# The convolution's sequence array with a channel's 64 chunks side by side

**Trace summary.** How to read it: one execution, slowest core, us unless ns; L and a number is a source line. 1 busy time by engine, 2 the same in 40 slices (tenths; PEclk the granted TensorE clock), 3 DMA queues, 4 the chain that set the end, 5 groups by cost and what they waited for, 6 DMA issues and landing times. The chain is left out here.

```text
span 2118.2 us, 29454 instructions; the slowest of 8 cores (2069.0 to 2118.2 us)
## 1 busy us (share of the span) xinstructions
PE 1715.5 (81%) x9579; PEld 1326.4 (63%) x9579; DVE 1419.9 (67%) x3329; ACT 1028.1 (49%) x2020; POOL 759.4 (36%) x954
## 2 busy tenths in 40 slices
PE   4996778944989899958999999999999952765666
PEld 3875556733766665646777777777777731554444
DVE  5887881499949492036667677776666637876867
ACT  5886665945989976753333333333333211220211
POOL 1334443254424251004333444433334411331525
PEclk9997769976999955559999999999999975887788
DMA  3225554223867688862111111111110019999992
GB/s 86 76 74 121 130 131 114 86 71 79 191 163 193 163 186 177 188 197 69 40 41 40 42 51 49 51 49 40 41 35 21 11 33 200 231 245 180 248 252 87
DMA packets 245720, 237.54 MB, mean 112 GB/s; under 512 B 19064, under 2 KB 180088, under 8 KB 245568
## 3 DMA queue, kind: packets, MB, share of 16 engines
q1 hardware_dynamic: 207344, 215.02, 41.0%
q10 hardware_dynamic: 37072, 18.28, 3.1%
q0 software_dynamic: 1152, 2.36, 0.5%
HBM read 199.42 MB, written 36.17 MB: 111 GB/s over the span
## 5 line engine op out<-in xcount | busy, mean ns | idle before, releaser
L1348 POOL TENSOR_TENSOR rstdc<-varc,minus_half 128x1 f32<-128x1 f32 x192 | 153.3, 798 | 523.9 <-DVE varc L1212 523.9
L853 ACT ACTIVATE carry<-states 32x126 f32<-32x126 f32 x512 | 222.6, 435 | 56.1 <-POOL states L954 49.0
L1685 DVE SCALAR_TENSOR_TENSOR mixed<-expert,gate,mixed 128x512 f32<-128x512 f32 x224 | 194.8, 915 | 52.9 <-DMA expert<-in_TW1T 52.2
L67 PE MATMUL zp<-g_hi,gw_hi 128*128 128x512 f32 x512 | 207.2, 405 | 21.4 <-DVE gw_lo L1311 21.4
L775 PE MATMUL yp<-pg_out,carry 128*128 128x128 f32 x512 | 166.7, 419 | 64.8 <-ACT carry L853 64.8
L67 PE MATMUL zp<-g_hi,gw_lo 128*128 128x512 f32 x512 | 203.2, 397 | 0.0
L67 PE MATMUL zp<-g_lo,gw_hi 128*128 128x512 f32 x512 | 203.1, 397 | 0.0
L775 PEld LDWEIGHTS yp<-pg_out,carry 128*128 128x128 f32 x512 | 103.7, 253 | 118.5 <-ACT carry L853 65.8
L770 PE MATMUL yp<-taps,u 128*64 128x128 f32 x1024 | 166.9, 415 | 0.0
L1157 ACT ACTIVATE hp<-hp,gate_bias 128x512 f32<-128x512 f32 x64 | 42.4, 663 | 254.6 <-PE hp L67 254.6
L911 DVE TENSOR_TENSOR scan_a<-scan_same,states 128x64 f32<-128x64 f32 x248 | 75.1, 303 | 123.1 <-ACT states L809 114.7
(11 more groups left out here) (229 smaller groups left out, 4682.7 us busy)
## 6 DMA issues: line engine op xcount, KB each, us to landing
taps<-kernel_d SPq DMA_DIRECT2D x128, 256.0 KB, 4.7
expert<-in_TW1T SPq DMA_DIRECT2D x128, 256.0 KB, 11.0
expert<-in_TW2T SPq DMA_DIRECT2D x128, 256.0 KB, 7.0
x_t<-in_x_rev SPq DMA_DIRECT2D x64, 256.0 KB, 2.8
pg_in<-powers_d SPq DMA_DIRECT2D x128, 128.0 KB, 3.7
pg_out<-powers_d SPq DMA_DIRECT2D x128, 128.0 KB, 3.3
y_d<-y_s ACTq DMA_DIRECT2D x64, 256.0 KB, 3.5
y_t<-y_d SPq DMA_DIRECT2D x64, 256.0 KB, 3.3
```

Of the source, the lines that this page charges most:

```text
L67: done = nc.tensor.matmul(out_, a, b, start=(first and k == 0 and m == 0), stop=(last and k == pairs - 1 and m == 2))
L853: last = nc.scalar.activation(carry[to:to + N, n % CR, :, q // 2, q % 2, 1:CH], states[N * q:N * q + N, b % XR, 1:CH, m, g:g + PAIR].rearr ...
L1348: nc.gpsimd.tensor_tensor(rstdc[:, which, i], varc[:, which, i], s.minus_half[:, :], ALU.pow).then_inc(root[which], 1)
L1685: nc.vector.scalar_tensor_tensor(mixed[:, n % 4], expert[:, a % RING], gate[:, e:e + 1], base_w[:, r] if e == 0 else mixed[:, n % 4], ALU. ...
```

**Old kernel.**

- time, median of 3 runs (lowest, highest): 2138.54 us (2128.95, 2201.12)
- span of the profiled execution, slowest core: 2118.2 us
- spans of the 8 cores: 2069.0 to 2118.2 us
- TensorE matmuls busy: 1715.5 us (81%)
- VectorE busy: 1419.9 us (67%)
- ScalarE busy: 1028.1 us (49%)
- GpSimd busy: 759.4 us (36%)

**Reference program.**

```python
x = x + _layernorm(_L0_attn_ref(_layernorm(x), ...))     # L = 8192, D = 512
x = x + _layernorm(_L0_ffn_ref(_layernorm(x), ...))
# _L0_attn_ref:
x_in = x @ in_W.T + in_b
u = jnp.swapaxes(x_in, 1, 2)
dt = jnp.exp(log_dt)
A = (-jnp.exp(log_A_real) + 1j * A_imag)
dtA = A * dt[:, None]
K = jnp.exp(dtA[:, :, None] * jnp.arange(Lseq))
Ceff = Cc * (jnp.exp(dtA) - 1.0) / A
k = 2.0 * jnp.einsum('hn,hnl->hl', Ceff, K).real
y = irfft(rfft(u, n=2 * Lseq) * rfft(k, n=2 * Lseq))[..., :Lseq]   # causal convolution
y = y + u * D_skip[:, None]
```

**Change tried.**

`u` becomes [128 positions, 512 channels, 64 chunks]. The store of a chunk's projection writes with a step of 64 elements, and the two matmuls of the convolution that read a channel read 64 neighbouring elements. The setup's scratch, which lay in the end of `u`, goes into the buffers in which the powers are built later (`pw`, `pw_tmp`, `pq`, `pq_tmp`) and a small array of its own; some pieces share a place. The constraint that the setup must end before the chunks reach its scratch falls away. The cut diff:

```diff
-        room = u[:, :, :].rearrange("p c d -> p (c d)")
-        took = [CH * D - 14 * POW * G - D - P]
-        setup_chunk = took[0] // D
...
+        pw_flat = pw[:, :, :, :, :].rearrange("p s g m j -> p (s g m j)")
+        early, wide, late = taker(pw_flat), taker(pw_flat), taker(pw_flat)
+        beside = taker(pw_tmp[:, :, :, :].rearrange("p g m j -> p (g m j)"))
+        pq_wide = taker(pq[:, :, :, :].rearrange("p g m j -> p (g m j)"))
+        pq_beside = taker(pq_tmp[:, :, :].rearrange("p g j -> p (g j)"))
+        kept = sb("kept", [P, 3, G])
+        in_bias, ones_stage = early(1, D)[:, 0], early(1, P)[:, 0]
+        w_stage = early(KD, D)
+        la_dt = beside(2, G)
+        a_im = kept[:, 2:3]
+        c_ri = pq_beside(2, G)
...
-                assert done[0] + 1 <= setup_chunk, (done[0], setup_chunk)
-
...
-                        nc.scalar.activation(u[:, c], up[:, c % 2, :], ACT.Copy).then_inc(u_stored, 1)
+                        nc.scalar.activation(u[:, :, c], up[:, c % 2, :], ACT.Copy).then_inc(u_stored, 1)
...
                                 last = nc.tensor.matmul(xp[rows, n % 2, at:at + CH], v[:, n % 2, j, q // 2, of:of + N],
-                                                        u[:, :, (n * PAIR + j) * Q + q],
+                                                        u[:, (n * PAIR + j) * Q + q, :],
                                                         start=True, stop=True, skip_group_check=True)
...
-                                nc.tensor.matmul(yp[CH * h:CH * h + CH, n % YR, j, pair], u[:, :, g * Q + q],
+                                nc.tensor.matmul(yp[CH * h:CH * h + CH, n % YR, j, pair], u[:, g * Q + q, :],
                                                  taps[:, r, q], start=True, stop=False, skip_group_check=True)
...
-            u = sb("u", [P, CH, D])
+            u = sb("u", [P, D, CH])
```

More of the change, by code:

```diff
@@ L126, in project_and_powers, with taker, take @@
         SETUP_SHARE = 12 * G
-        room = u[:, :, :].rearrange("p c d -> p (c d)")
-        took = [CH * D - 14 * POW * G - D - P]
-        setup_chunk = took[0] // D
[L133 to L147, removed]
+        def taker(room):
+            taken = [0]
+            def take(*shape, dt=F32):
+                n = math.prod(shape)
+                t = room[:, taken[0]:taken[0] + n]
+                taken[0] += n
+                if dt is not F32:
+                    t = t.bitcast(dt)
+                names = "abc"[:len(shape)]
+                return t.rearrange(f"p ({' '.join(names)}) -> p {' '.join(names)}",
+                                   **dict(zip(names, shape)))
+            return take
+        pw_flat = pw[:, :, :, :, :].rearrange("p s g m j -> p (s g m j)")
[9 more added lines that the diff above has]
+        c_ri = pq_beside(2, G)
         WIDE = (POW, G)
@@ L358, in exp_of @@
                     link(nc.vector.scalar_tensor_tensor(dst, p, 1.0, e_int.bitcast(F32), ALU.add, ALU.mult), size)
[L361 to L364, removed]
+                two = [early(2, G) for _ in range(3)]
+                two_i = early(2, G, dt=I32)
+                exp_of(kept[:, 0:2], la_dt, two[0], two[1], two[2], two_i, 2 * G)
+                minus_a, dt_ = kept[:, 0], kept[:, 1]
                 dve.wait_ge(w_split, 1)
@@ L376, in _ @@
                 work[0] = 0
-                re_k, ph_k = take(*WIDE), take(*WIDE)
+                re_k, ph_k, r_, p_ = (wide(*WIDE) for _ in range(4))
+                k_ = pq_wide(*WIDE)
                 link(nc.vector.scalar_tensor_tensor(re_k[:, 0], minus_a, -1.0, dt_, ALU.mult, ALU.mult))
@@ L382, in _ @@
                     link(nc.vector.tensor_scalar(re_k[:, k], re_k[:, 0], float(2 ** k), None, ALU.mult))
-                ang, trn = take(1, G)[:, 0], take(1, G)[:, 0]
+                ang, trn = beside(1, G)[:, 0], beside(1, G)[:, 0]
                 link(nc.vector.tensor_tensor(ang, a_im[:, 0], dt_, ALU.mult))
@@ L396, in _ @@
                     link(nc.vector.tensor_tensor(ph_k[:, k], ang, trn, ALU.subtract))
[L398 to L403, removed]
+                mag = r_
+                exp_of(mag, re_k, r_, p_, k_, k_.bitcast(I32), POW * G)
+                half, sq = ph_k, p_
                 sin_h, cos_h = k_, re_k
@@ L428, in _ @@
                 wr, wi = w_pow[:, 0, 0], w_pow[:, 1, 0]
-                den, t, qr, qi, cr, ci, wm = (take(1, G)[:, 0] for _ in range(7))
+                den, t, qr, qi, cr, ci, wm = (late(1, G)[:, 0] for _ in range(7))
                 link(nc.vector.tensor_tensor(den, minus_a, minus_a, ALU.mult))
```

**Estimate beforehand.** The convolution was taken as bounded by the order scan, scaling, output, stretched by TensorE's bursts; -11, -25 and -42 make -78 us, less 5 us allowed for stores, net about -73: 2065 us, between 2020 and 2110.

**Effect.** The edit saved 4.4% of the run time.

The changed kernel took 2026.96 us (median of 4 runs, 2020.6 to 2034.56), the kernel before 2152.1 us (4 runs, 2128.95 to 2201.12). Runs in which one half of the chip ran at a lower clock are left out of every ratio, and where most timed runs of a variant were such, the time of its profiled run is given. The ratio is 0.9558, with a 95% interval of 0.9499 to 0.9616; it goes with some 2120 us for the kernel before, which took 2117 to 2120 us beside the later runs (medians of 7). The profiled execution has a span of 2028.0 us, where the one before had 2118.2.

The account below looks back on a forecast made before the run.

Parts of the forecast that it names:

- its example: Scan operation on VectorE, said to begin inside a 2.10 us burst and last 2.45 us; right after the burst 0.23 us.
- The rule "neighbouring or not": Bursts streaming u with a step of 2 KB stop other engines' SBUF access; contiguous reads were expected to end the stalls.
- The first input phase: Convolution from 350 us, 16 bursts: shrinks from 49 to about 38 us (-11) as the stalls go.
- The wait for the first scan: Convolution, the batch's 62 scan steps: about 100 us as run, 72 undisturbed; the wait falls by about 25 us.
- the scan's pace while TensorE was idle: Scan's first two operations: 95 fit into 55 us with TensorE idle, so 1.16 us a step.
- the pace as run: Scan's first two operations: 44 fit into 55 us with bursts running, so 2.5 us a step.
- The two phases that mix input and output: About 505 to 733 us: run by TensorE, ScalarE and DMA at 5.8 instead of 7.1 us for 32 units (-42).
- Output alone: Pure output of the convolution, from 733 to 918 us: stays as it is.
- The strided stores: ScalarE's 64 stores of u, 592 ns each, become strided writes, seemingly off the critical order; allowed 5 us.
- The feared case: Strided stores block others: 64 steps before 341 us grow 1.9 us each, +120 us, about 2185 us; slower by over 2%: 0.05.

**Why the prediction was right, and where its terms were off.**

The prediction said that the convolution is bounded by the order of scan, scaling and output, that TensorE's stepped reads of `u` hold up the other engines, and that the reads from neighbouring places would take some 73 us off the time: 2065 us, between 2020 and 2110, faster by over 2% at 0.82. The kernel took 2026.96 us, 0.9558 of the time before (0.9499 to 0.9616). Direction and mechanism held, and the stated range held the time, with 7 us to spare at its lower end: two of the terms were off by 11 and 7 us in opposite directions and by luck partly cancelled, a gain of 5 us was left out, and the time before was taken some 20 us too high.

**The main cause.** In the kernel before, the elements of the 64 chunks that an input matmul streams lay 2,048 bytes apart. With that step alone put back into the changed kernel, the profiled time was 2126.76 us beside 2120.44 us for the kernel before: the whole gain in time is gone, though the convolution stays 8.7 us shorter than before with its weight loads from neighbouring elements. A burst of 32 such matmuls takes 2.1 us instead of 0.63 us and, which costs more, most VectorE, ScalarE and GpSimd operations that overlap it last until about its end: a scan operation of 0.22 us took 2.45 us, a ScalarE copy of 0.60 us 2.43 us, a GpSimd scaling of 0.73 us 2.56 us. With bursts of the same 2.1 us that stream neighbouring elements the convolution took 504.5 us, against 559.8 with the step and 479.7 as changed. So about 55 of 80 us are the stall of the other engines, and 25 the burst's length. The prediction read its example with one slip: the scan operation of 2.45 us began 0.18 us ahead of the burst, not inside it, and GpSimd ran beside it. The reading holds all the same: in a kernel that changed the step from unit to unit (a unit takes in 8 channels), a VectorE operation took 1.95 us beside a burst of 2.1 us with GpSimd idle.

**The rule "neighbouring or not" was too coarse.** The prediction put the stall down to the step of 2 KB and took neighbouring elements to be the cure. With a step of 2,032 bytes, equally far from neighbouring, the burst took 1.14 us, no operation was held up (no scan operation took over 0.77 us, 0.76 in the changed kernel), and the kernel took 2047.5 us. In the kernel that changed the step from unit to unit, 16, 64 and 1,040 bytes gave 1.1 us a burst, and 256, 512, 1,024 and 2,048 bytes gave 2.1 us and the stall. The slow level belongs to those powers of two; 128 bytes was not tried, nor multiples of 256 bytes that are no power of two. Why the memory serves them so is not shown by any run; that their elements fall into the same part of it is only argued.

The Trainium skill's page "SBUF — State Buffer", in the section "Door 1: The DMA port swizzle", says that consecutive accesses run at full rate inside a line of 16 bytes and pay for each new line. The trace agrees up to 64 bytes: a burst takes 0.63 us for neighbours, 1.11 us at a step of 16 bytes, and no more at 64. The second rise, to 2.1 us at the powers of two from 256 bytes, is measured here.

The same page's section "SBUF: two separate sides" says that among the engines only the port pair shared by VectorE and GpSimd makes one wait, and that TensorE and ScalarE never wait. The trace differs: ScalarE's copy of 0.60 us took 2.43 us beside a burst with the step of 2,048 bytes. Here the measurement decides.

**The terms of the sum.** By the first and last starts in the traces:

- The first input phase (from the first input matmul to the first scan operation), forecast from 49 to 38 us (-11), went from 48.6 to 26.4 (-22.2). This was the term furthest off. The prediction gives no working for it and names the stall as the cost; the burst's own length, which the sum doesn't have, sets this phase. Sixteen bursts that are each 1.47 us shorter make 23.5 us, and with bursts of 2.1 us from neighbouring elements, which hold up nobody, the phase took 46.7 us.
- The wait for the first scan (up to the first output matmul that adds a carried state), forecast -25, measured -26.4 (103.9 to 77.5). Reading the scan's pace while TensorE was idle, 1.16 us a step, gave this term nearly exactly; the pace as run, read as 2.5 us, was 2.3, as the scan began 3.9 us into the window.
- The two phases that mix input and output, forecast -42, measured -35.1 (230.0 to 194.9), or 6.1 us a unit instead of 5.8. There the DMA engines' share rose from 0.75 to 0.87 and TensorE's granted clock fell from 0.97 to 0.84. Which of them kept the phases from 5.8 us is not shown: bursts of 2.1 us from neighbouring elements lengthened them by only 4.7 us, but at a granted clock of 0.96.
- Output alone, forecast unchanged, measured -5.1. The weight loads of 64 columns (236 ns with the step, 149 without, in the mixed phases) account for most of it: with their step put back alone this phase took 185.5 us instead of 180.9, and the convolution 12 us longer in the mean of the 8 cores, 17 on the slowest. The prediction named these loads and gave them no term.
- The strided stores were allowed 5 us, and the convolution began 5.3 us later. Each of the 64 stores went from 592 to 1094 ns; that they are what delayed the start is not shown, as the setup's scratch moved too and no run put either back alone. The feared case, that they block the others and add 120 us, didn't come: VectorE's 128x1024 multiplications of the powers beside them took 1225 ns before and after.

The sum of these is -83.5 us, ten more than forecast. Of the remaining distance to the measured time some 20 us are in the base: the forecast started from 2138.54 us, the median of three runs up to 2201.12 us, while the kernel before took 2117 to 2120 us at the median beside the later runs. The rest, 6.7 us behind the convolution, the change doesn't touch, and there the cores of one profile differ by 45 to 49 us.

**What to carry to other kernels.**

When an operation takes several times its usual length and ends together with a burst on another engine, look at that engine's access pattern: the price of a bad stride was paid mostly by engines that didn't have it. For what TensorE streams, neighbouring elements are best (0.63 us a burst here), but avoiding the power-of-two steps of 256 to 2,048 bytes brings most of it: 2,032 instead of 2,048 bytes gave 86% of the difference in the convolution. Put the stride on the side that runs less often, as the 64 stores here: each went from 592 to 1094 ns and the convolution began 5.3 us later, while the 2,048 streams they serve made it 80 us shorter.

**What was unexpected in the hardware.**

The burst's time has three levels by the step, 0.63, 1.1 and 2.1 us, with nothing between among the nine steps tried, and only the third holds up VectorE, ScalarE and GpSimd. Most of what overlaps a burst then ends within 0.25 us of the burst's end, and some operations slip through half-way: in the kernel before one that began at 431.67 us, just ahead of a burst of 2.09 us, ended after 1.12 us. A scan operation of 0.22 us reached 2.45 us that way.

The step alone doesn't do it: with the output's weight loads of 64 columns put back to 2,048 bytes, each took 236 ns instead of 149, and no scan operation took over 0.79 us, though bursts of stepped streams had stretched them to 2.45.

With every input matmul issued four times over into the same place a burst took 4.43 us for 128, 35 ns each, while the burst without repeats takes 0.63 us for 32, 20 ns each; with each issued twice it took 1.15 us for 64, 18 ns each. So a repeated instruction is a poor ruler for a matmul's cost; a wider stream of 288 neighbouring elements gave the length that was meant (2.12 to 2.15 us for 2.1).
